# Three image pairs in turn through the text steps of a fused image and text kernel, and the identity turns inside them removed

## The chip, the cores and the metric

One core of a Trainium2 chip runs the whole kernel. The metric is the device time of one launch in microseconds, the median over repeated runs.

## The reference, cut to what matters

Three parts are computed, for a batch of 8.

An image filter, ten iterations on each of 8 images of 256 x 256, each iteration dependent on the one before:

```python
u = sigmoid(o / EPS)
for _ in range(MAXITER):                      # 10
    u_nabla = conv(u, nabla_w)                # differences down and across
    q = q - TAU * (u_nabla[:, 0] * vf1 + u_nabla[:, 1] * vf0)
    q = maximum(q, 0.0)
    Tq = conv([vf1 * q, vf0 * q], div_w)
    u = sigmoid((o - Tq) / EPS)
u1 = (o - Tq) / EPS
```

A text encoder of four layers on 8 sequences of 128 tokens, width 256: attention with 16 heads, projection, residual, layer norm, then a feed-forward of width 1024, residual, layer norm. Last, a fusion: each image's 256 rows and its 128 text rows form 384 tokens; they pass a norm, windowed attention with a sink (8 heads, 2 of keys), a residual, a norm, a feed-forward with squared relu, and a count of spikes over five steps, which is added.

## The kernel before, in words

The kernel is written by hand for each engine. SP, POOL (GpSimd), PE (TensorE), ACT (ScalarE) and DVE (VectorE) each have a list of steps in a fixed order, and semaphores join them. Nothing is scheduled by a program: the order of the calls inside `first_step`, `block_step`, `fuse_first`, `fuse_step`, `fuse_late` and `fuse_end` is the order on the engine, and it stands once for each engine.

Images are worked on in four pairs. A pair fills the 128 partitions with 4 rows of 256 in each (128 x 1024 f32). One iteration is twelve instructions of VectorE: `columns_apart` (L1718) and `rows_apart` (L1731) take differences of u, `columns_weighed` (L1724) and `rows_weighed` (L1737) weigh them, `advance_columns` (L1748) and `advance_rows` (L1753) move the state `q_st`, `flux_rows` and `flux_cols` (L1759, L1765) make p1 and p0, `divergence_columns`, `divergence_rows`, `divergence_both` (L1770 to L1780) take their divergence, and `divergence_out` (L1784) ends it. ScalarE's `filter_out` then makes the next u by a tanh (L1091) or, in a pair's last iteration, scales the result into `f_out` (L1097). Two small transfers by SP (`rows_below`) bring u's row of the neighbouring partition, which `rows_apart` waits for, and two (`rows_above`) bring p1's, which `divergence_rows` waits for. There is one buffer for u, one for q. Pairs 0 to 3 follow each other: all ten iterations of one, then the next.

Text is worked on in 16 blocks, four layers by four pairs of sequences. `block_step(a, f, ...)` joins the attention of block a and the feed-forward of block f = a - 1. On TensorE it runs `carry_attn` and `project_out(f)` (L644; it waits for `normalise`, L1798 on VectorE), `scores` (L605), `values` (L589), `turn_ffn` (L539; waits for the normed rows that ScalarE's `norm_attn`, L1146, makes from VectorE's `moments_attn`, L1802, and `shift_attn`, L1822), two `hold_clock` (L677: four transposes of the identity each, whose results nobody reads), then `turn_probs` (L615), `ff1` (L658), `attend`, `ff2` (L669), `turn_rden` (L635), `keys` and `queries` (L554). ScalarE does 32 exponentials with sums in a step (`exps`, L1104) and most copies out of PSUM. VectorE does four `head_max` (L1789) between the filter's instructions. `BLOCK_ITERS` gives each of the 16 steps two filter iterations, 32 in all; steps 0 to 4 of the fusion take the other eight, as `FUSE_ITERS = [2, 1, 2, 1, 2, 0, 0, 0]`.

The fusion goes sequence by sequence: `fuse_first`, four `fuse_step`, two `fuse_late`, `fuse_end`. Step n does the attention of n and the feed-forward of n - 1; on VectorE `tile_max` (L1969), `tile_normalise` (L1977), `residual` (L1987), `moments_y` and `count_spikes` stand between filter instructions. In what follows the step with a = LAST is the seam between text and fusion.

## Time and profile before

| | |
|---|---|
| median of 3 runs | 990.42 us (987.7 to 991.5) |
| profiled execution: time | 990.68 us |
| profiled execution: span | 988.9 us |
| busy TensorE, VectorE, ScalarE, GpSimd | 91%, 84%, 71%, 12% |
| chain that ended last, by engine | DVE 47%, PE 24%, ACT 18%, issue 8%, DMA 2%, POOL 1% |
| DMA engines, share of the span | 11.7% |

The span is the time from the first to the last instruction on the core. Busy time is the union of an engine's instructions, and a matmul's end is modelled, so TensorE's 91% is no measure of its array. The chain is followed back from the last instruction through whatever released each. A row of the timeline shows a group of like instructions: its start, its length, the engine and the line of the kernel, and in brackets the idle time before it with what ended it.

### The profile page before, as it was taken

How to read it: one execution, taken by the hardware profiler on the slowest of the kernel's cores; microseconds unless marked ns; L12 is line 12 of the kernel's file. 1: busy time of each engine (PE TensorE's matmuls, PEld its weight loads, DVE VectorE, ACT ScalarE, POOL GpSimd, SP SyncE). 2: the span in 40 equal slices, each digit the busy share in tenths (PEclk: the TensorE clock that was granted, in tenths of full speed). 3: DMA queues.
4: the chain of work that ended last, by engine and by line, in shares of the span. 5: the costliest groups of instructions: out<-in, count | busy, mean ns of one | idle time of the engine just before them, and what ended most of it. 6: DMA issues, size and time to landing. Idle time of an engine off the chain costs nothing.

```text
span 988.9 us, 18677 instructions
## 1 busy us (share of the span) xinstructions
PE 900.7 (91%) x6860; PEld 689.1 (70%) x6860; DVE 833.7 (84%) x1160; ACT 700.3 (71%) x2252; POOL 119.5 (12%) x147
## 2 busy tenths in 40 slices
PE   6599999999999999999999997989998998999997
PEld 5377767777777777777777775767675766767675
DVE  5989999999999999999999998887799599442543
ACT  2776877887877787887786775657767686766842
POOL 5201111101101101101101111001011111000000
PEclk8699999999999999999999999799999999999999
DMA  5312120121010211010220010000001000100000
GB/s 155 113 39 80 30 96 16 58 92 43 17 48 11 71 59 36 14 48 20 66 77 17 12 38 11 12 22 12 28 17 38 17 22 11 49 27 2 18 1 32
DMA packets 24923, 38.98 MB, mean 39 GB/s; under 512 B 4000, under 2 KB 20608, under 8 KB 23552
## 3 DMA queue, kind: packets, MB, share of 16 engines
q1 hardware_dynamic: 24448, 36.74, 11.7%
q0 software_dynamic: 384, 1.05, 0.5%
q8 instruction: 55, 0.90, 0.4%
q14 instruction: 36, 0.29, 0.1%
HBM read 22.21 MB, written 5.24 MB: 28 GB/s over the span
## 4 chain that ended last, share of the span: by engine, by line
DVE 47%; PE 24%; ACT 18%; issue 8%; DMA 2%; POOL 1%; SPq 0%; DVEq 0%; POOLq 0%; ACTq 0%
ACT prob L1104 8%; PE ps_t L865 6%; DVE f L1753 4%; DVE neg_max L1789 4%; PE ps_m L876 4%; DVE f L1780 4%; DVE f L1784 4%; DVE p L1765 4%; DVE f L1775 4%; ACT u L1091 3%; DVE f L1770 3%; DVE f L1718 2%; DVE f L1737 2%; DVE f L1748 2%; DVE f L1724 2%
## 5 line engine op out<-in xcount | busy, mean ns | idle before, releaser
L1104 ACT ACTIVATE prob<-ps_s,neg_max 128x128 f32<-128x128 f32 x512 | 181.7, 407 | 4.2 <-DVE neg_max L1789 4.2
L1104 ACT ACTIVATION_READ_ACCUMULATOR prob<-ps_s,neg_max 128x1 f32 x512 | 126.4, 248 | 0.0
L669 PE MATMUL ps_t<-w,hidT 128*128 128x256 f32 x512 | 125.7, 383 | 0.0
L1112 ACT ACTIVATE probT<-ps_t 128x512 f32<-128x512 f32 x128 | 80.8, 631 | 45.1 <-PE ps_t L615 29.8
L669 PEld LDWEIGHTS ps_t<-w,hidT 128*128 128x128 f32 x512 | 91.0, 190 | 12.1 <-issue 2.8
L615 PE MATMUL ps_t<-ident,prob 128*128 128x128 f32 x512 | 82.7, 286 | 13.0 <-ACT probT L1112 8.1
L865 PE MATMUL ps_t<-km,w_fc 128*128 128x384 f32 x256 | 91.5, 492 | 1.4 <-ACT km L1302 1.4
L615 PEld LDWEIGHTS ps_t<-ident,prob 128*128 128x128 f32 x512 | 59.9, 145 | 40.1 <-ACT prob L1104 19.8
L1789 DVE TENSOR_REDUCE neg_max<-ps_s 128x8 f32<-128x1024 f32 x64 | 77.4, 1212 | 1.2 <-PE ps_s L605 1.2
L1361 ACT ACTIVATE prob<-ps_s,neg_max 128x128 f32<-128x128 f32 x192 | 54.1, 376 | 26.1 <-DVE neg_max L1970 25.7
L658 PE MATMUL ps_t<-hT_f,w 128*128 128x256 f32 x256 | 65.2, 399 | 3.3 <-ACT hT_f L1116 3.3
L554 PE MATMUL ps_s<-hT_a,w_attn 128*128 128x256 f32 x256 | 67.2, 399 | 0.8 <-ACT hT_a L1131 0.8
L865 PEld LDWEIGHTS ps_t<-km,w_fc 128*128 128x128 f32 x256 | 46.2, 190 | 26.1 <-ACT km L1302 1.9
L876 PE MATMUL ps_m<-w_pr,o_all 128*128 128x256 f32 x256 | 63.8, 385 | 0.0
L658 PE MATMUL ps_y<-hT_f,w 128*128 128x256 f32 x256 | 60.6, 379 | 0.0
L1091 ACT ACTIVATE u<-f 128x1024 f32<-128x1024 f32 x36 | 38.1, 1059 | 30.4 <-DVE f L1784 30.4
L658 PEld LDWEIGHTS ps_t<-hT_f,w 128*128 128x128 f32 x256 | 49.5, 199 | 13.2 <-ACT hT_f L1116 6.6
L1718 DVE TENSOR_TENSOR f<-u 128x1024 f32<-128x1024 f32 x40 | 48.9, 1224 | 11.3 <-ACT u L1091 9.9
L1146 ACT ACTIVATE h<-ps_y,shift_a,rstd_a 128x256 f32<-128x256 f32 x32 | 16.4, 563 | 53.2 <-DVE shift_a L1822 53.2
L554 PEld LDWEIGHTS ps_s<-hT_a,w_attn 128*128 128x128 f32 x256 | 46.9, 198 | 9.1 <-issue 3.0
L1731 DVE TENSOR_TENSOR f<-u 128x1024 f32<-128x1024 f32 x40 | 48.9, 1222 | 4.3 <-DMA u<-u 4.0
L1780 DVE TENSOR_TENSOR f<-f 128x1024 f32<-128x1024 f32 x40 | 48.9, 1222 | 3.7 <-issue 0.3
(179 smaller groups left out, 2007.4 us busy)
## 6 DMA issues: line engine op xcount, KB each, us to landing
w<-in_w SPq DMA_DIRECT2D x8, 1024.0 KB, 5.0
u<-u SPq DMA_DIRECT2D x80, 63.0 KB
p<-p SPq DMA_DIRECT2D x80, 63.0 KB
w_attn<-in_w_attn SPq DMA_DIRECT2D x4, 768.0 KB, 4.7
out<-w SPq DMA_DIRECT2D x7, 384.0 KB, 2.6
o_all<-in_o SPq DMA_DIRECT2D x4, 512.0 KB, 4.2
...
```

The source lines that it names most:

```text
L554: last = mm(dst, w_attn[:, c, D * w + P * m:D * w + P * m + P], hT_a[:, k % 2, c], start=(c == 0), stop=(c == KC - 1))
L615: last = tr(ps_t[:, 1, P * hh:P * hh + P], prob[:, n % 2, 4 * half + hh], ident[:])
L658: last = mm(ff_banks[j % 2][:, D * (m % 2):D * (m % 2) + D], w1[:, c, P * m:P * m + P], hT_f[:, c], start=(c == 0), stop=(c == KC - 1))
L669: last = mm(ps_t[:, 0, D * t:D * t + D], hidT[:, m, P * t:P * t + P], w2[:, m], start=False, stop=(m == MC - 1), skip_group_check=True)
L865: last = mm(ps_t[:, m % 2, 0:TOK], w_fc[:, c, P * m:P * m + P], xn2T[:, c], start=(c == 0), stop=(c == KC - 1))
L876: last = mm(dst, hid_f[:, m, P * t:P * t + P], w_pr[:, m], start=(m == 0), stop=(m == MC - 1))
L1091: A(u[:, 0:RPP, 0:IMG], fa, ACT.Tanh, scale=0.25).then_inc(s["act_tanh"], 1)
L1104: last = A(prob[:, n % 2, hh], ps_s[n % 2][:, hh], ACT.Exp, scale=-1.0, bias=neg_max[:, n % 2, hh:hh + 1], accum_out=den)
L1112: A(probT[:, 4 * half:4 * half + 4].rearrange("p h k -> p (h k)"), ps_t[:, 1], ACT.Copy).then_inc(s["act_pT"], 1)
L1718: tt(fb, u[:, 0:RPP, 1:], u[:, 0:RPP, 0:IMG], ALU.subtract).then_inc(s["u_cols"], 1)
L1780: tt(fa, fa, fb, ALU.add).then_inc(s["div_rc"], 1)
L1789: dve.tensor_reduce(neg_max[:, n % 2], ps_s[n % 2][:], AX.X, ALU.min).then_inc(s["dve_max"], 1)
```

## The change

Iterations j = 0 to 29 now go round pairs 0, 1, 2 (`pair_of(j) = j % 3`), and 30 to 39 are pair 3's. Each of the three has its own u and its own q; buffers of the fusion (`qz`, `xn2`), unused during the text, serve for one of them. `divergence_out` writes into the pair's u, and the tanh is done there in place. The first step and the seam do one iteration, the fourteen between them two, and fusion steps 0 to 4 two each. `hold_clock` is no longer called in the text's `block_step`; four calls stay in the seam and three in `fuse_first`. The seam has its own `seam_step`. The calls are in another order on all engines, in the text, the seam and the fusion. SP asks for u's rows of the next iteration ahead of p1's of this one.

The diff, cut:

```diff
 
 BLOCKS = LAYERS * PAIRS
 LAST = BLOCKS - 1
-BLOCK_ITERS = [2, 2, 2, 2, 2, 2, 2, 2, 2, 2, 2, 2, 2, 2, 2, 2]
+BLOCK_ITERS = [1, 2, 2, 2, 2, 2, 2, 2, 2, 2, 2, 2, 2, 2, 2, 1]
 TEXT_ITERS = sum(BLOCK_ITERS)
-FUSE_ITERS = [2, 1, 2, 1, 2, 0, 0, 0]
+FUSE_ITERS = [2, 2, 2, 2, 2, 0, 0, 0]
 FUSE_MID = 4
-assert TEXT_ITERS >= ITERS * (PAIRS - 1) and TEXT_ITERS + sum(FUSE_ITERS) == ITERS * PAIRS and sum(FUSE_ITERS[:5]) == sum(FUSE_ITERS)
+RING = PAIRS - 1
+assert TEXT_ITERS == ITERS * RING and TEXT_ITERS + sum(FUSE_ITERS) == ITERS * PAIRS and sum(FUSE_ITERS[:5]) == sum(FUSE_ITERS)
+
+
+def pair_of(j):
+    return j % RING if j < TEXT_ITERS else RING
+
+
+def round_of(j):
+    return j // RING if j < TEXT_ITERS else j - TEXT_ITERS
+
+
+def former(j):
+    return j - RING if j < TEXT_ITERS else j - 1
+
+
+def ring_of(j):
+    return pair_of(j) % RING
 
...
-        u = sb("u", [P, RPP + 1, IMG + 1])
+        u_own = sb("u_own", [P, (RPP + 1) * (IMG + 1)])
+        u_third = sb("u_third", [P, (RPP + 1) * (IMG + 1)])
+        q_third = sb("q_third", [P, RPP, IMG])
+        qz = sb("qz", [P, 2, KC, TOK])
         f3 = sb("f3", [P, 3, RPP, IMG])
-        fa, fb, q_st = f3[:, 0], f3[:, 1], f3[:, 2]
+        fa, fb = f3[:, 0], f3[:, 1]
         p1 = sb("p1", [P, RPP + 1, IMG])
...
+        u_ring = [in_rows(u_own[:]), in_rows(qz[:].rearrange("p a c n -> p (a c n)")), in_rows(u_third[:])]
+        q_ring = [f3[:, 2], xn2[:].rearrange("p a t n -> p (a t n)")[:, 0:RPP * IMG].rearrange("p (r c) -> p r c", r=RPP), q_third[:]]
...
                 for i in range(its):
+                    if it + i + 1 < TEXT_ITERS and k:
+                        rows_below(it + i + 1)
                     rows_above(it + i)
                     if k == 0:
-                        (first_weights if i == 0 else first_ff_out)()
-                    if i == 1 and k < PAIRS - 1:
-                        load_images(k + 1).then_inc(s["l_img_rest"], 16)
+                        load_images(1)
+                        first_weights()
+                        first_ff_out()
+                        load_images(2)
+                        rows_below(it + i + 1)
+                    if it + i + 1 == TEXT_ITERS:
+                        rows_below(it + i + 1)
                     if i == 0 and k % PAIRS == PAIRS - 1 and l + 1 < LAYERS:
                         load_projections(l + 1)
                     if i == 0 and k % PAIRS == 0 and l:
                         load_out(l)
                     if i == 1 and k % PAIRS == 0 and l:
                         load_ff_in(l)
-                    rows_below(it + i + 1)
                     pair_done(it + i)
-                if its == 1 and k % PAIRS == 0 and l:
-                    load_ff_in(l)
                 if k % PAIRS == 0 and l:
                     load_ff_out(l)
+                if k == 1:
...
-            def block_step(a, f, it, its):
+            def block_step(a, f, it):
                 carry_attn(f)
                 project_out(f)
                 scores(a, 0)
                 values(a)
                 turn_ffn(f)
-                hold_clock(a)
-                hold_clock(a)
                 turn_probs(a, 0, 0)
                 ff1(f, 0)
+                ff1(f, 1)
                 turn_probs(a, 0, 1)
-                ff1(f, 1)
                 ff1(f, 2)
+                attend(a, 0)
                 turn_probs(a, 1, 0)
-                attend(a, 0)
                 scores(a, 1)
                 turn_probs(a, 1, 1)
                 ff1(f, 3)
+                attend(a, 1)
                 carry_ffn(f)
                 ff2(f, range(0, 1))
...
+            def seam_step(a, f, it):
+                carry_attn(f)
+                project_out(f)
+                scores(a, 0)
+                fuse_start()
+                values(a)
+                turn_ffn(f)
...
+                for _ in range(4):
+                    hold_clock(BLOCKS)
+                fuse_queries(0)
+                fuse_values(0)
...
             def first_tanh(pair):
-                A(u[:, 0:RPP, 0:IMG], o_all[:, pair], ACT.Tanh).then_inc(s["act_tanh"], 1)
+                j = pair if pair < RING else TEXT_ITERS
+                act.wait_ge(l_img[pair], 16)
+                if pair == RING:
+                    act.wait_ge(s["act_img"], 1)
+                elif pair:
+                    act.wait_ge(s["c_edge"], 2 * RING - 2)
+                A(u_ring[ring_of(j)][:, 0:RPP, 0:IMG], o_all[:, pair], ACT.Tanh).then_inc(s["act_tanh"], 1)
 
             def filter_out(it):
-                pair = it // ITERS
+                pair = pair_of(it)
+                w = u_ring[ring_of(it)][:, 0:RPP, 0:IMG]
                 act.wait_ge(s["dve_div"], it + 1)
-                if it % ITERS < ITERS - 1:
-                    A(u[:, 0:RPP, 0:IMG], fa, ACT.Tanh, scale=0.25).then_inc(s["act_tanh"], 1)
+                if round_of(it) < ITERS - 1:
+                    A(w, w, ACT.Tanh, scale=0.25).then_inc(s["act_tanh"], 1)
                 else:
-                    if pair + 1 < PAIRS:
-                        act.wait_ge(s["l_img_rest"], 16 * (PAIRS - 1))
-                        first_tanh(pair + 1)
                     act.wait_ge(s["st_img"], 16 * pair + 16)
-                    A(f_out[:], fa, ACT.Copy, scale=0.5).then_inc(s["act_img"], 1)
+                    A(f_out[:], w, ACT.Copy, scale=0.5).then_inc(s["act_img"], 1)
+                    if pair == 0:
+                        first_tanh(RING)
 
...
-            def block_step(a, f, it, its):
+            def block_step(a, f, it):
                 norm_attn(f)
                 exps(a, 0, 0)
                 ffn_in(f)
+                probs_out(a, 0, 0)
                 exps(a, 0, 1)
-                probs_out(a, 0, 0)
                 values_out(a)
                 hidden_out(f, 0)
+                exps(a, 1, 0)
                 probs_out(a, 0, 1)
...
             def columns_apart(it):
-                if it == ITERS:
-                    dve.wait_ge(s["l_img_rest"], 16 * (PAIRS - 1))
+                u = u_ring[ring_of(it)]
                 dve.wait_ge(s["act_tanh"], it + 1)
+                if it:
+                    dve.wait_ge(s["div_rc"], it)
                 tt(fb, u[:, 0:RPP, 1:], u[:, 0:RPP, 0:IMG], ALU.subtract).then_inc(s["u_cols"], 1)
 
...
-                stt(fa, o_all[:, it // ITERS], 4.0, fa, ALU.mult, ALU.subtract).then_inc(s["dve_div"], 1)
+                stt(u_ring[ring_of(it)][:, 0:RPP, 0:IMG], o_all[:, pair_of(it)], 4.0, fa, ALU.mult, ALU.subtract).then_inc(s["dve_div"], 1)
...
-            def block_step(a, f, it, its):
+            def block_step(a, f, it):
                 columns_apart(it)
+                rows_apart(it)
                 columns_weighed(it)
                 moments_attn(f)
                 head_max(a, 0)
                 shift_attn(f)
+                advance_columns(it)
+                rows_weighed(it)
+                advance_rows(it)
+                flux_rows(it)
+                flux_cols(it)
+                head_max(a, 1)
+                divergence_columns(it)
+                divergence_rows(it)
+                divergence_both(it)
+                divergence_out(it)
+                columns_apart(it + 1)
+                head_max(a, 2)
+                rows_apart(it + 1)
+                columns_weighed(it + 1)
+                head_max(a, 3)
+                rows_weighed(it + 1)
+                advance_columns(it + 1)
+                reciprocals(a, 0)
+                advance_rows(it + 1)
+                flux_rows(it + 1)
+                flux_cols(it + 1)
+                divergence_columns(it + 1)
+                moments_ffn(f)
+                divergence_rows(it + 1)
+                reciprocals(a, 1)
+                divergence_both(it + 1)
+                normalise(a, 0)
+                normalise(a, 1)
+                divergence_out(it + 1)
+                if f >= BLOCKS - PAIRS:
+                    norm_ffn_last(f)
+                if f < BLOCKS - PAIRS:
+                    shift_ffn(f)
+                restart()
+
+            def seam_step(a, f, it):
+                columns_apart(it)
+                moments_attn(f)
...
```

VectorE, from the attention's normalise of one text step to `shift_attn` of the next. L1798 is normalise, L1780 and L1784 the last two of an iteration, L1718 and L1724 the first two of the next, L1802 and L1805 the moments. Before:

```order
L1798 TENSOR_TENSOR attnT<-ps_m,rden 128x2x128
L1798 TENSOR_TENSOR attnT<-ps_s,rden 128x2x128
L1827 SCALAR_TENSOR_TENSOR shift<-mv,rstd 128x2
L1622 ISA
L1718 TENSOR_TENSOR f<-u 128x1024
L1724 TENSOR_TENSOR f<-f,vf 128x1024
L1802 BN_STATS stats_a<-ps_y 128x6 x2
L1805 BN_AGGR mv_a<-stats_a 128x2 x2
L1789 TENSOR_REDUCE neg_max<-ps_s 128x8
L1822 SCALAR_TENSOR_TENSOR shift_a<-mv_a,rstd_a 128x2
```

With the change, where L1897 is normalise, L1883 `divergence_out`, L1814 `columns_apart`, L1828 `rows_apart`, L1820 `columns_weighed`, and `qz`, `u_own` and `u_third` are the three u:

```order
L1897 TENSOR_TENSOR attnT<-ps_m,rden 128x2x128
L1897 TENSOR_TENSOR attnT<-ps_s,rden 128x2x128
L1883 SCALAR_TENSOR_TENSOR u_third<-o_all,f 128x4x256
L1926 SCALAR_TENSOR_TENSOR shift<-mv,rstd 128x2
L1717 ISA
L1814 TENSOR_TENSOR f<-u_own 128x1024
L1828 TENSOR_TENSOR f<-u_own 128x1024
L1820 TENSOR_TENSOR f<-f,vf 128x1024
L1901 BN_STATS stats_a<-ps_y 128x6 x2
L1904 BN_AGGR mv_a<-stats_a 128x2 x2
L1888 TENSOR_REDUCE neg_max<-ps_s 128x8
L1921 SCALAR_TENSOR_TENSOR shift_a<-mv_a,rstd_a 128x2
```

`divergence_out` has moved behind normalise, and `rows_apart` ahead of the moments: between normalise and moments there are now four instructions of 128 x 1024 where there were two.

TensorE, the same step, from `values` (L589) over `turn_ffn` (L539) and the identity turns (L677) to the first `ff1` (L658). Before:

```order
L589 MATMUL ps_m<-w_attn,hT_a 128x256 x4
L539 MATMUL ps_y<-ident,h 128x128 x4
L677 MATMUL ps_t<-ident 128x128 x8
L615 MATMUL ps_t<-ident,prob 128x128 x4
L658 MATMUL ps_t<-hT_f,w 128x256 x4
```

With the change (L633 `values`, L583 `turn_ffn`, L659 `turn_probs`, L702 `ff1`):

```order
L633 MATMUL ps_m<-w_attn,hT_a 128x256 x4
L583 MATMUL ps_y<-ident,h 128x128 x4
L659 MATMUL ps_t<-ident,prob 128x128 x4
L702 MATMUL ps_t<-hT_f,w 128x256 x4
L702 MATMUL ps_y<-hT_f,w 128x256 x4
```

The eight identity turns between the normed rows' transposes and those of the probabilities are gone, and the second group of probabilities comes after two `ff1`.

## Rows read from the trace of the kernel before

**Rows 1.** The page, TensorE's granted clock in 40 slices, tenths of full speed.
```profile
PEclk8699999999999999999999999799999999999999
```

**Rows 2.** Windows: stretch, length, busy (x) PE, PEld, DVE, ACT, POOL, clock, DMA, GB/s.
```profile
54.44:568.37 513.93, 479.79 (x3540) 376.54 (x3539) 501.00 (x594) 395.08 (x1440) 63.27 (x70) 1.00 0.14 44
568.37:610.82 42.45, 38.16 (x274) 30.20 (x273) 39.26 (x58) 29.79 (x105) 6.52 (x7) 0.96 0.08 29
610.82:662.85 52.03, 43.45 (x363) 33.61 (x365) 43.81 (x74) 29.46 (x73) 5.15 (x9) 0.87 0.03 9
662.85:705.22 42.37, 40.41 (x344) 29.99 (x336) 31.21 (x55) 30.82 (x77) 3.97 (x4) 1.00 0.07 23
705.22:752.72 47.50, 44.96 (x383) 32.41 (x384) 44.91 (x68) 33.74 (x83) 5.72 (x4) 0.96 0.07 20
752.72:794.84 42.12, 38.79 (x311) 28.48 (x309) 31.19 (x57) 29.59 (x74) 3.96 (x4) 1.00 0.09 29
794.84:841.96 47.12, 44.17 (x384) 31.88 (x385) 44.86 (x69) 33.72 (x83) 5.72 (x4) 1.00 0.08 29
```

**Rows 3.** Timeline of VectorE, one text step: start, length, line, op, [idle before].
```profile
309.11 0.41 DVE L1798 TENSOR_TENSOR attnT<-ps_s,rden 128x256 f32<-128x256 f32 x1
...
309.98 1.23 DVE L1718 TENSOR_TENSOR f<-u 128x1024 f32<-128x1024 f32 x1 [0.39 <-ACT u L1091]
311.24 1.23 DVE L1724 TENSOR_TENSOR f<-f,vf 128x1024 f32<-128x1024 f32 x1
312.38 0.75 DVE L1802 BATCH_NORM_STATS2 stats_a<-ps_y 128x6 f32<-128x256 f32 x2
...
314.57 0.16 DVE L1822 SCALAR_TENSOR_TENSOR shift_a<-mv_a,rstd_a 128x2 f32<-128x2 f32 x1
```

**Rows 4.** Timeline of TensorE, the same text step.
```profile
306.82 0.44 PE L635 MATMUL ps_s<-ident,rden_w 128*128 128x128 f32 x2
...
309.58 1.99 PE L644 MATMUL ps_y<-w_attn,attnT 128*128 128x256 f32 x8 [0.15 <-DVE attnT L1798]
...
315.84 0.66 PE L539 MATMUL ps_y<-ident,h 128*128 128x128 f32 x4 [1.27 <-ACT h L1146]
316.33 1.04 PE L677 MATMUL ps_t<-ident 128*128 128x128 f32 x8
...
318.15 1.99 PE L658 MATMUL ps_t<-hT_f,w 128*128 128x256 f32 x8 [0.25 <-ACT hT_f L1116]
...
329.21 0.66 PE L561 MATMUL ps_t<-ident,hT_r 128*128 128x128 f32 x4 [0.60 <-POOL hT_r L481]
...
346.13 1.99 PE L644 MATMUL ps_y<-w_attn,attnT 128*128 128x256 f32 x8 [0.15 <-DVE attnT L1798]
```

**Rows 5.** Timeline of ScalarE, the copy of the turned reciprocals.
```profile
307.46 0.42 ACT L1125 ACTIVATE rden<-ps_s 128x256 f32<-128x256 f32 x1
```

**Rows 6.** Timeline of TensorE, the last text step but one and the last.
```profile
535.67 0.66 PE L539 MATMUL ps_y<-ident,h 128*128 128x128 f32 x4 [2.31 <-ACT h L1146]
...
537.98 3.14 PE L658 MATMUL ps_t<-hT_f,w 128*128 128x256 f32 x8
...
574.24 0.93 PE L539 MATMUL ps_y<-ident,h 128*128 128x128 f32 x4 [2.31 <-ACT h L1146]
```

**Rows 7.** Windows, inside the last text step but one.
```profile
538.00:539.00 1.00, 1.00 (x4) 0.82 (x4) 0.97 (x2) 1.00 (x7) 0.00 (x0) 0.50 0.00 0
```

**Rows 8.** Timeline of VectorE, the first step.
```profile
38.10 2.35 DVE L1789 TENSOR_REDUCE neg_max<-ps_s 128x8 f32<-128x1024 f32 x2
...
53.56 0.41 DVE L1798 TENSOR_TENSOR attnT<-ps_s,rden 128x256 f32<-128x256 f32 x1
```

**Rows 9.** Timeline of VectorE, the last text step and the start of fusion.
```profile
566.47 0.41 DVE L1798 TENSOR_TENSOR attnT<-ps_s,rden 128x256 f32<-128x256 f32 x1
...
610.82 1.23 DVE L1731 TENSOR_TENSOR f<-u 128x1024 f32<-128x1024 f32 x1 [2.56 <-DMA u<-u]
```

**Rows 10.** Timeline of VectorE, fusion step 3, one iteration.
```profile
784.57 0.96 DVE L1987 TENSOR_TENSOR w<-ps_s,x 128x768 f32<-128x768 f32 x1 [5.53 <-PE ps_s L847]
```

641 lines of the change are left out of this document (322 added, 319 removed).

## The prediction

> **What bounds the kernel now.** I read the page first, then a table of stretches, then the three engines of one text step in order of time, and last the granted clock. The page shows TensorE at full clock almost throughout, with dips in slices 1, 2 and 26 alone [rows 1]. The table by stretches shows VectorE busy 501.00 of 513.93 us over fourteen text steps and TensorE busy 479.79 of it: two engines near their limit, so a bound has to be found inside one step [rows 2].
>
> A text step repeats every 36.55 us (309.58 to 346.13 on TensorE) [rows 4]. On VectorE the second normalise of attention starts at 309.11 and lets the next go at about 309.44; call that moment N [rows 3]. ScalarE's tanh keeps the next `columns_apart` back by 0.39 us; the dependent `columns_weighed` starts 1.26 us behind it, an independent instruction 1.14 us behind that; the moments start at 312.38, N + 2.94, and `shift_attn` at 314.57 [rows 3]. TensorE has waited for N (0.15 us), does the output projection, scores and values, then stands 1.27 us until the normed rows come at 315.84, N + 6.40. It fills the time from 316.33 on with eight identity turns (1.04 us), and after one group of transposes and 0.25 us reaches the first `ff1` at 318.15 [rows 4]. From there it is almost never idle: 0.60 us for GpSimd and 0.15 at the end. So the step is a loop through both engines: N, moments, ScalarE's norm, TensorE's long run, normalise. What is worth something is what shortens that loop.
>
> **The change, part by part.** Text steps, fourteen of them. Twelve filter instructions per iteration and two iterations per step stay. With three pairs in turn, no instruction waits for the tanh of the iteration just ended: 0.39 us less on VectorE. The new order also parts dependent neighbours; at 0.12 us each (1.26 against 1.14) about three per step are saved. VectorE alone would then need about 35.8 us instead of 36.55. The new work on ScalarE is none in a step; the tanh lies elsewhere. SP issues the same four small transfers per step, the one into u an iteration earlier, so its landing is no wait.
>
> The new order moves something else. Between N and the moments there now stand `divergence_out`, `columns_apart`, `rows_apart` and `columns_weighed`: four large instructions at 1.14 us and the small shift, 4.65 us, where 2.94 stood. From moments to the normed rows on TensorE the trace has 315.84 - 312.38 = 3.46 us [rows 3, 4], so the rows come at N + 8.1 instead of N + 6.4. Against that, normalise runs earlier against TensorE: the turn of the reciprocals at 306.82 is followed by ScalarE's copy of 0.42 us [rows 5] and a normalise of 0.41 us, some 1.3 us in all, while TensorE has 2.4 us of queries and carry before the projection. TensorE thus reaches it about 1.1 us behind N, and stands 8.1 - 1.1 - 5.0 = 2.0 us before the normed rows (5.0 is 309.58 to the end of values). Then 2.3 us to the first `ff1` (318.15 - 315.84), as before, for exps and the hidden rows end it. From `ff1` to the next projection there are 27.98 us less the waits that go (0.60, 0.15 and about 0.4 of restart and of a wait on a copy): 26.8. The loop is 8.1 + 2.3 + 26.8 - 1.1 = 36.1; I take 36.0. The removed turns (about 0.9 us) are worth nothing by themselves: the wait for exps and hidden rows stands in their place.
>
> **The price of the clock.** In two text steps of the trace TensorE stood 2.31 us for the normed rows [rows 6]. Both times its clock then fell from 2.4 to 1.2 GHz, with the identity turns there; 538 to 539 us has a granted clock of 0.50 [rows 7], while the stretch with gaps of 1.27 us has 1.00 [rows 2]. In the changed step 2.0 us of idle are followed by some 0.9 and 0.5 us more, which the identity turns filled in part: 3.4 us idle of about 4.3. This is emptier than what came before either fall. At half clock the first `ff1` group took 3.14 us against 1.99 as only its beginning was slow [rows 4, 6]; a fall costs between 1.15 us and twice that, and I take 1.3. Before the change it cost little, as TensorE then waited 0.6 to 0.8 us longer elsewhere; in the new order TensorE has no wait left behind `ff1`, so the 1.3 us lie on the loop. Step: 37.3 us. Fourteen make 522.2, and 1.5 for the last-layer norm on VectorE that now stands between N and the moments: 523.7 against 512.9, from the second normalise at 53.56 to the one at 566.47 [rows 8, 9]: **+10.8**.
>
> First step: it does one filter iteration instead of two. Head maxima waited at 38.10 behind filter work [rows 8]; they come some 1.7 us earlier, and one pair of key copies moves behind the reciprocals. The normalise at 53.56 moves by **-2.2** (0 to -4; the two added tanh instructions, 1.1 us each on ScalarE, lie where it waits for TensorE).
>
> Seam and first fusion step: the seam keeps one iteration of two (12 instructions, about 13.7 us of VectorE go) and becomes TensorE's: its gap of 2.31 us shrinks, as `ffn_in` stands ahead of exps. I take -3. In the fusion step the wait of 2.56 us for u's rows goes [rows 9], for pair 3's tanh is made during the text; the first maxima come some 4 us earlier against the step before. Part of it is given back, for VectorE was busy 43.81 of the 52.03 us and the two iterations stay [rows 2]. Together **-5.5** (-2 to -9).
>
> Fusion steps 1 to 4: the two iterations land in steps 1 and 3, which VectorE could afford with 5.53 us idle at one place and 42.12 us in all [rows 2, 10]. Steps with two iterations took 47.50 and 47.12 us on VectorE, of which busy 44.91 and 44.86 [rows 2]. Four of them lie between 179.6 (all waits gone) and 189; I take 46.1 each, 184.4 against 179.1 (42.37 + 47.50 + 42.12 + 47.12): **+5.3**. TensorE was busy 40.41 and 38.79 us in the steps with one iteration and has room [rows 2]. Orders of the last fusion steps: 0, plus or minus 1.5, TensorE full in both.
>
> Sum: -2.2 + 10.8 - 5.5 + 5.3 = +8.4. The profiled execution took 990.68 us (span 988.9 and 1.8 around it), 0.3 above the median of 990.42: **999 us**.
>
> **Rivals.** *The clock holds* (ends faster). For it: gaps of 1.27 us brought no fall (1.00 over fourteen steps, to two digits), and the new one (2.0) is under the 2.31 that did; the later idle pieces are broken by turns. Then the text is 14 x 36.0 + 1.5 = 505.5, -7.4, fusion +3.3: -2.2 - 7.4 - 5.5 + 3.3 = -11.8, **979 us**. It decides if the clock reads 1.00 between 90 and 530 us in the new profile. The Trainium skill (TensorE: Matmul & The Clock Gate, HAM oscillation) blames longer idle gaps between bursts of matmuls than any text step here has; by that rule this rival's time would come. The trace does not agree at the two gaps of 2.31 us.
>
> *The clock falls in some steps only*: half the price, 6.5 us in the text less 14 x 0.6 of the shorter loop; with the other terms about 0: **989 us**, range 985 to 993.
>
> *VectorE's second iteration in every fusion step breaks the fusion chain*: each maximum queues behind filter work, TensorE idles 3 us a step, falls to half clock (0.96 in the stretch from 705.22 shows a beginning [rows 2]) and two steps become 50 us: 8 more than forecast, **1007 us**.
>
> *The rotation does nothing*: should the halo of u still be late, the 2.56 us stay and the seam gains 3; this lies inside the range.
>
> **How the numbers follow.** Forecast case 0.43, clock holds 0.32, some steps 0.18, broken fusion 0.07. Likeliest case alone: 994 to 1004. Runs differ by 0.4%, so 0.5%, 5 us, is what can be told from no change: 985.5 to 995.4 is the same. Slower: 0.43 x 0.85 + 0.07 + a little of the third = 0.45. Faster: 0.32 x 0.85 + 0.18 x 0.15 = 0.30. Same: 0.25. The range must reach the clock-holds case: 977 to 1005.
>
> **What would show it.** Right: text steps of 37 to 37.6 us with a clock of about 0.95, TensorE's idle before `L583` (the normed rows) 1.7 to 2.2 us, VectorE waiting about 1.5 us a step on ScalarE's reciprocals; fusion steps of 45.5 to 46.5 us on VectorE. The clock step is wrong if the granted clock is 1.00 over the text; the loop is wrong if steps are under 35.8 or if VectorE has no wait while the clock dips. The fusion term is wrong if steps 1 and 3 stay at 42 us.

## The result, and the profile after

The changed kernel takes 987.16 us (median of 20 runs, 985.44 to 989.35) against 991.53 us (20 runs) before: a ratio of 0.9957, 95% interval 0.9944 to 0.9970. It is 0.43% faster; the interval excludes no change, though the difference is smaller than 0.5%, below which the prediction spoke of the same time. The forecast was 999 us and slower; the value lies inside the range, but on the other side of no change. The profiled execution took 988.04 us with a span of 986.0, against 990.68 and 988.9.

First the page of the changed kernel: the granted clock in 40 slices and the chain that ended last.

```profile
PEclk8799999999999999999999999999999999999999
...
PE 57%; DVE 25%; ACT 9%; issue 8%; DMA 1%; POOL 1%; DVEq 0%; another core or an unknown queue 0%; POOLq 0%; ACTq 0%
```

A 9 is nine tenths or more. The dip at the first fusion step [rows 1] is gone; the falls in the text are too short for a slice of 25 us to show and are read from the windows below (0.96 for the text). The chain runs through TensorE for 57% (24% before) and through VectorE for 25% (47%).

The windows of the changed kernel (columns as in [rows 2]): first step, text, seam with the first fusion step, fusion steps 1 to 4, tail; then two single text steps.

```profile
0.00:50.36 50.36, 33.10 (x215) 25.60 (x216) 24.57 (x44) 24.93 (x93) 16.00 (x39) 0.83 0.53 152
50.36:568.09 517.73, 476.22 (x3417) 375.29 (x3417) 498.69 (x589) 393.38 (x1437) 77.97 (x70) 0.96 0.13 41
568.09:652.25 84.16, 75.30 (x626) 58.58 (x626) 72.32 (x125) 58.83 (x178) 11.27 (x16) 1.00 0.08 28
652.25:831.77 179.52, 169.46 (x1384) 119.92 (x1385) 173.89 (x264) 128.90 (x310) 12.68 (x16) 0.99 0.08 25
831.77:986.00 154.23, 142.28 (x1100) 102.63 (x1100) 62.52 (x139) 95.33 (x238) 5.21 (x10) 0.99 0.06 21
308.07:345.33 37.26, 34.31 (x245) 27.00 (x245) 35.73 (x42) 28.25 (x104) 5.59 (x5) 0.95 0.18 62
345.33:381.32 35.99, 32.74 (x245) 25.83 (x245) 35.55 (x42) 28.14 (x104) 5.41 (x5) 1.00 0.10 33
```

| stretch (from one event to the same event) | before | after | measured | forecast |
|---|---|---|---|---|
| start to second normalise of the first step | 53.56 | 50.36 | -3.2 | -2.2 |
| from there fourteen text steps, to the second normalise of the last | 512.91 | 517.73 | +4.8 | +10.8 |
| last text step's second normalise to the x2 turn of fusion step 1 | 93.75 | 84.16 | -9.6 | -5.5 |
| fusion steps 1 to 4 | 175.88 | 179.52 | +3.6 | +5.3 |
| tail | 152.8 | 154.2 | +1.4 | 0 |

The seam begins at the second normalise of the last text step (566.47 before, 568.09 after); some of the expectations below call this event the second normalise of the seam. The x2 turn (`turn_x2`) is TensorE's transposes of the rows that the fusion's feed-forward takes in. The measured column adds up to the -2.9 us of the spans. So the text did become slower, as forecast, and everything else together took it back.

VectorE's timeline of one text step of the changed kernel:

```profile
308.07 0.42 DVE L1897 TENSOR_TENSOR attnT<-ps_s,rden 128x256 f32<-128x256 f32 x1 [0.90 <-ACT rden L1199]
308.41 1.22 DVE L1883 SCALAR_TENSOR_TENSOR u_third<-o_all,f 128x1024 f32<-128x1024 f32 x1
309.54 0.16 DVE L1926 SCALAR_TENSOR_TENSOR shift<-mv,rstd 128x2 f32<-128x2 f32 x1
309.61 1.22 DVE L1814 TENSOR_TENSOR f<-u_own 128x1024 f32<-128x1024 f32 x1
310.75 1.22 DVE L1828 TENSOR_TENSOR f<-u_own 128x1024 f32<-128x1024 f32 x1
311.88 1.22 DVE L1820 TENSOR_TENSOR f<-f,vf 128x1024 f32<-128x1024 f32 x1
313.01 0.76 DVE L1901 BATCH_NORM_STATS2 stats_a<-ps_y 128x6 f32<-128x256 f32 x2
...
315.20 0.16 DVE L1921 SCALAR_TENSOR_TENSOR shift_a<-mv_a,rstd_a 128x2 f32<-128x2 f32 x1
...
345.33 0.42 DVE L1897 TENSOR_TENSOR attnT<-ps_s,rden 128x256 f32<-128x256 f32 x1 [0.89 <-ACT rden L1199]
```

Four image operations and the shift stand between normalise and moments. With N 0.33 us behind the start of the normalise, as in [rows 3], the moments start at N + 4.61 (4.65 forecast, 2.94 before) and the rows reach TensorE at 316.47, N + 8.07 (8.1 forecast). At the end VectorE waits 0.90 us for the copy of the reciprocals. TensorE in the same step, whose clock fell, and then in the next, whose clock did not:

```profile
316.47 0.66 PE L583 MATMUL ps_y<-ident,h 128*128 128x128 f32 x4 [1.96 <-ACT h L1220]
317.87 0.66 PE L659 MATMUL ps_t<-ident,prob 128*128 128x128 f32 x4 [0.74 <-ACT prob L1178]
318.78 3.37 PE L702 MATMUL ps_t<-hT_f,w 128*128 128x256 f32 x8 [0.26 <-ACT hT_f L1190]
321.94 2.24 PE L702 MATMUL ps_y<-hT_f,w 128*128 128x256 f32 x8
```

```profile
353.74 0.66 PE L583 MATMUL ps_y<-ident,h 128*128 128x128 f32 x4 [1.96 <-ACT h L1220]
355.14 0.66 PE L659 MATMUL ps_t<-ident,prob 128*128 128x128 f32 x4 [0.74 <-ACT prob L1178]
356.05 1.99 PE L702 MATMUL ps_t<-hT_f,w 128*128 128x256 f32 x8 [0.25 <-ACT hT_f L1190]
357.88 1.89 PE L702 MATMUL ps_y<-hT_f,w 128*128 128x256 f32 x8
```

Ahead of the turn of the normed rows TensorE stands 1.96 us in both (forecast 2.0), then 0.74 and 0.26 us. In the first of the two steps shown the two `ff1` groups take 3.37 and 2.24 us, in the second 1.99 and 1.89: 1.73 us more. Of these 1.27 reach the loop (37.26 us against 35.99), with clocks of 0.95 and 1.00 in the windows above. The lengths of the fourteen steps are 36.04, then 37.26 or 37.27 six times, 36.70 to 37.14 four times, 35.99 twice, and 38.42 for the last, which also carries the last-layer norm. The granted clock falls in twelve of the fourteen, at half clock for about 4 us each time.

### The profile page after: what moved, and what is told of

It is laid out like the page before. It is cut to its first block, busy times and chain, and to the rows that moved or that the text cites. A ratio compares the mean times of both kernels' runs of the same rounds, so it can differ in the third digit from the quotient of the medians.

```text
span 986.0 us, 18482 instructions
## 1 busy us (share of the span) xinstructions
PE 896.4 (91%) x6740; PEld 682.0 (69%) x6740; DVE 832.0 (84%) x1160; ACT 701.4 (71%) x2252; POOL 123.1 (12%) x151
## 4 chain that ended last, share of the span: by engine, by line
PE 57%; DVE 25%; ACT 9%; issue 8%; DMA 1%; POOL 1%; DVEq 0%; another core or an unknown queue 0%; POOLq 0%; ACTq 0%
PE ps_t L713 11%; PE ps_t L702 7%; PE ps_t L932 6%; PE ps_t L659 5%; PE ps_y L702 5%; ACT prob L1178 3%; PE ps_s L598 3%; PE ps_m L943 3%; DVE f L1820 2%; DVE neg_max L1888 2%; DVE f L1828 2%; PE ps_s L671 2%; PE ps_s L649 2%; PE ps_s L879 2%; PE ps_m L671 2%
## 5 line engine op out<-in xcount | busy, mean ns | idle before, releaser
L713 PE MATMUL ps_t<-w,hidT 128*128 128x256 f32 x512 | 119.1, 380 | 0.0
L713 PEld LDWEIGHTS ps_t<-w,hidT 128*128 128x128 f32 x512 | 93.3, 190 | 10.6
L659 PE MATMUL ps_t<-ident,prob 128*128 128x128 f32 x512 | 83.0, 286 | 15.4 <-ACT prob L1178 11.3
L659 PEld LDWEIGHTS ps_t<-ident,prob 128*128 128x128 f32 x512 | 59.8, 145 | 36.4 <-ACT prob L1178 20.9
L702 PE MATMUL ps_t<-hT_f,w 128*128 128x256 f32 x256 | 79.5, 466 | 3.9 <-ACT hT_f L1190 3.9
L702 PEld LDWEIGHTS ps_t<-hT_f,w 128*128 128x128 f32 x256 | 56.8, 233 | 16.8 <-ACT hT_f L1190 7.4
L702 PE MATMUL ps_y<-hT_f,w 128*128 128x256 f32 x256 | 62.0, 386 | 0.0
L2072 DVE TENSOR_REDUCE rmax<-ps_s 128x4 f32<-128x512 f32 x48 | 32.8, 683 | 28.6 <-PE ps_s L879 28.6
L702 PEld LDWEIGHTS ps_y<-hT_f,w 128*128 128x128 f32 x256 | 49.5, 198 | 7.1
L518 POOL TENSOR_TENSOR hT_r<-hT_f,cols 128x512 f32<-128x512 f32 x16 | 28.6, 1784 | 194.1 <-DVE u_third L1883 64.3
L943 PEld LDWEIGHTS ps_m<-w_pr,o_all 128*128 128x128 f32 x256 | 45.6, 190 | 7.0 <-issue 0.4
```

The costliest lines, as they stand in the source:

```text
L659: last = tr(ps_t[:, 1, P * hh:P * hh + P], prob[:, n % 2, 4 * half + hh], ident[:])
L702: last = mm(ff_banks[j % 2][:, D * (m % 2):D * (m % 2) + D], w1[:, c, P * m:P * m + P], hT_f[:, c], start=(c == 0), stop=(c == KC - 1))
L713: last = mm(ps_t[:, 0, D * t:D * t + D], hidT[:, m, P * t:P * t + P], w2[:, m], start=False, stop=(m == MC - 1), skip_group_check=True)
L943: last = mm(dst, hid_f[:, m, P * t:P * t + P], w_pr[:, m], start=(m == 0), stop=(m == MC - 1))
L2072: link(dve.tensor_reduce(rmax[:, hb], quad[hb].rearrange("p (h k) -> p h k", h=4), AX.X, ALU.max))
```

## The experiments

All medians stand beside the kernel before on the same chip, whose own median lay between 990.3 and 991.9 us. One call of `hold_clock` is four identity transposes; the experiments move two calls at a time, which the expectations call two turns or a pair of turns. The lengths of steps and the numbers of falls are those of one profiled execution of each kernel.

### The clock in the text steps

**turns_in_gap**, in TensorE's `block_step`:

```diff
                 values(a)
+                hold_clock(a)
+                hold_clock(a)
                 turn_ffn(f)
```

> The changed kernel with two identity turns (8 transposes, some 1 us at full clock) in each text step ahead of turn_ffn, where TensorE stands idle for 1.96 us. My theory: the text step of the changed kernel has two lengths, 36.0 us where the granted clock stays at 2.4 GHz and 37.1 to 37.3 us where it falls to 1.2 GHz right behind that idle time; with the turns the idle time is 0.9 to 1.1 us, the clock stays up in all steps, each is 36.0 us because VectorE has no idle time left in it, and the text (second normalise of the first step to that of the last) is 505 to 507 us instead of 517.7: about 975.5 us in all. Rival A: the clock falls for what TensorE does behind turn_ffn, not for the idle time ahead of it; then the steps stay at 37.3 and the time at 988. Rival B: the turns hold turn_ffn back; then the normed rows are late and a step is longer than 37.3, above 990.

Measured: 984.06 us, ratio 0.9897 (0.9861 to 0.9933). The clock falls in six of the twelve full text steps between the first and the last; those are 37.2 to 37.3 us, the other steps 36.0 to 36.3. It falls in the last text step too (39.21 us). TensorE in a fallen step of this kernel:

```profile
310.25 1.04 PE L721 MATMUL ps_t<-ident 128*128 128x128 f32 x8
312.39 0.66 PE L583 MATMUL ps_y<-ident,h 128*128 128x128 f32 x4 [1.10 <-ACT h L1222]
...
314.69 3.60 PE L702 MATMUL ps_t<-hT_f,w 128*128 128x256 f32 x8 [0.26 <-ACT hT_f L1192]
```

The idle time ahead of the turn is down from 1.96 to 1.10 us and the clock still falls behind it (3.60 us for the first `ff1` group). My theory as it was written falls: the idle time ahead of `turn_ffn` is at most a part of the cause.

**turns_back**, the same two lines behind `turn_ffn(f)`, as the kernel before has them.

> The changed kernel with the two identity turns back where the kernel before had them, behind turn_ffn. The idle 1.96 us ahead of turn_ffn stays, what follows it (0.74 and 0.26 us idle) is filled. If the idle time ahead of turn_ffn decides, the clock falls as often as without them and the time stays at 988 (within 3 us). If the activity behind decides, the clock stays up, steps of 36.0 us and 975.5 us. In between: it falls in some of the steps.

Measured: 979.24 us, 0.9878 (0.9832 to 0.9925). The idle 1.96 us stand unchanged, yet six full steps are 36.0 us and the six in which the clock falls are 36.6 to 36.9; it falls in the last as well (38.23 us). So turns ahead of the rows and turns behind them leave the same number of falls in these two executions; a fall costs 1.27 us with the former and 0.65 to 0.9 with the latter. Which place is worth more in total is not shown: the runs lie at 980.27 to 986.54 us with the turns ahead and at 977.69 to 985.45 with the turns behind, and their intervals overlap. What follows the turn of the rows counts, however, and not only what precedes it.

**turns_both**, two lines ahead and two behind.

> The changed kernel with two identity turns ahead of turn_ffn and two behind it in each text step. Each pair alone left the clock to fall in six of thirteen steps (a fallen step cost 1.28 us with the turns ahead, 0.77 with those behind). Theory as it stands now: what lowers the clock is the sum of idle time around turn_ffn, both ahead and behind, so both pairs together hold it in all steps: 36.0 us each, and 6 x 0.77 less than with the pair behind, 979.2 - 4.6 = 974.5 us. Rival: half clock comes every so often whatever is filled in (the first loads, the seam); then the time stays at 979 to 984.

Measured: 975.11 us, 0.9833 (0.9811 to 0.9855). Windows of text, seam with first fusion step, fusion steps 1 to 4, tail:

```profile
50.15:554.44 504.29, 480.96 (x3641) 387.23 (x3641) 496.72 (x589) 392.76 (x1437) 77.67 (x70) 1.00 0.13 42
554.44:639.69 85.25, 76.50 (x626) 59.83 (x625) 72.40 (x126) 59.04 (x178) 11.58 (x17) 0.98 0.08 27
639.69:819.10 179.41, 169.42 (x1385) 120.07 (x1385) 173.82 (x264) 128.85 (x310) 12.67 (x16) 0.99 0.09 25
819.10:972.20 153.10, 140.72 (x1100) 101.61 (x1100) 62.38 (x139) 95.16 (x238) 5.21 (x10) 0.99 0.06 21
```

The text reads 1.00 and takes 504.29 us: all twelve full steps but one (36.34) are 35.98 to 36.00 us. Against the 517.73 us of the changed kernel, 13.4 us in the text are what four calls in each step are worth: the clock, since TensorE's work is the same but for these sixteen transposes, which lie in time that it otherwise waits. The two calls that the change took out give 8.6 of them back (509.13 us of text in turns_back); the two ahead of the rows never stood in the kernel before.

**before_no_turns**, the kernel before with its two `hold_clock` lines in `block_step` taken out.

> The kernel before with only the two identity turns of each text step taken out. There the idle time ahead of turn_ffn is 1.27 us, and behind it some 1.0 to 1.3 us would be idle that the turns filled. If the idle time ahead of turn_ffn has to be near 2 us to bring half clock, nothing changes: 990 to 992. If the turns carried the clock, it falls in most of the 14 text steps, 1.0 to 1.3 us each: 1003 to 1008. If they only stood in the way of turn_probs: 1 to 3 us faster.

Measured: 994.96 us, 1.0014 (0.9990 to 1.0038): no difference told. The clock does fall in seven of the fourteen text steps (with the turns in the last alone [rows 7]), and after them at about 575 to 582 and 619 to 630 us, but the first thirteen text steps are 36.1 to 36.9 us (36.05 to 36.67 with the turns) and the whole text takes 513.06 us (512.91). The branch of 1003 to 1008 us missed on the price of a fall: the turns did carry the clock there too, but a fall cost nothing. In a step without a fall TensorE waits further on:

```profile
329.62 0.66 PE L561 MATMUL ps_t<-ident,hT_r 128*128 128x128 f32 x4 [0.60 <-POOL hT_r L481]
```

In a fallen step (163.81 to 200.34 us) the same transposes come at 184.54 with no wait before them, and the step is 36.53 us long as against 36.54. So the removal of the two calls makes no difference that can be told alone, and costs 8 us with the new orders (turns_back against the changed kernel). The parts of this change have no prices of their own.

### The order of VectorE

**moments_early**, in VectorE's `block_step`:

```diff
                 rows_apart(it)
-                columns_weighed(it)
                 moments_attn(f)
+                columns_weighed(it)
                 head_max(a, 0)
                 shift_attn(f)
```

> The changed kernel with VectorE's moments of the attention rows one image operation earlier (columns_weighed of 1.13 us goes behind them), no turns anywhere. The rows are normed 1.1 us earlier, TensorE's idle time ahead of turn_ffn is 0.8 to 0.9 us instead of 1.96. If that idle time is what drops the clock: clock 1.00 in the text, steps of 36.0 us, text 505 to 507 us, about 975.5 us in all. If the missing turns are what drops it: no change in clock, and since VectorE's work is the same, a time within 2 us of 988.

Measured: 987.12 us, 0.9941 (0.9921 to 0.9962), the idle time 1.83 us instead of the 0.8 expected, the steps as in the changed kernel. The edit did not do what I meant, so it decides nothing about the clock. VectorE and GpSimd of this kernel:

```profile
349.80 0.25 DVE L1904 BATCH_NORM_AGGREGATE mv_a<-stats_a 128x2 f32<-128x6 f32 x2
349.96 1.19 DVE L1820 TENSOR_TENSOR f<-f,vf 128x1024 f32<-128x1024 f32 x1
...
352.20 0.15 DVE L1921 SCALAR_TENSOR_TENSOR shift_a<-mv_a,rstd_a 128x2 f32<-128x2 f32 x1
```

```profile
350.12 1.08 POOL L499 TENSOR_TENSOR var_eps_a<-mv_a,eps_c 128x2 f32<-128x2 f32 x1 [5.79 <-DVE mv_a L1904]
351.29 0.69 POOL L501 TENSOR_TENSOR rstd_a<-var_eps_a,pow_half 128x2 f32<-128x2 f32 x1
```

The moments are ready at 350.05, but the shift still stands behind the product and the maximum and starts at 352.20. Moreover GpSimd's sum of two numbers per partition, started beside the product of two SBUF operands, took 1.08 us; in the changed kernel, beside the maximum over PSUM, its mean is 0.194 us. The Trainium skill (SBUF - State Buffer, two separate sides) states that VectorE's operations with two SBUF inputs and GpSimd's take turns on a shared pair of ports, the loser waiting for the whole operation; the trace agrees: GpSimd's sum, started at 350.12, ends at 351.20, just after the product's end at 351.15.

**weigh_late**: the changed kernel with `columns_weighed(it)` behind `shift_attn(f)`, so that nothing stands between moments and shift but the maximum.

> The changed kernel with columns_weighed of the first iteration behind the moments, the maximum and the shift of the attention rows, no turns. In the run with the moments alone ahead of it the row statistics came 1.3 us earlier but the shift only 0.13 us, as it stood behind an image operation and GpSimd's sum of mv_a took 1.08 instead of 0.20 us beside that operation. Here nothing stands between: the shift and the maximum are 1.1 us earlier, idle time ahead of turn_ffn 0.8 us. If that idle time is one half of the cause, as with the turns ahead of turn_ffn: clock falls in about six steps, 984 us; if only the activity behind turn_ffn decides: 986 to 988.

Measured: 976.79 us, 0.9845 (0.9822 to 0.9868), without a single turn in the text; 7 us better than expected. Windows of one step whose clock fell and of one whose clock did not, then TensorE, the first two rows in the former and the last in the latter:

```profile
339.05:375.10 36.05, 34.23 (x245) 26.99 (x245) 35.56 (x42) 28.26 (x104) 5.60 (x6) 0.95 0.12 44
411.15:447.20 36.05, 32.82 (x245) 25.87 (x245) 35.57 (x43) 28.15 (x104) 5.60 (x6) 1.00 0.12 37
```

```profile
346.32 0.66 PE L583 MATMUL ps_y<-ident,h 128*128 128x128 f32 x4 [0.83 <-ACT h L1220]
...
348.62 3.58 PE L702 MATMUL ps_t<-hT_f,w 128*128 128x256 f32 x8 [0.25 <-ACT hT_f L1190]
...
427.70 0.65 PE L671 MATMUL ps_m<-probT,v 128*32 128x128 f32 x16 [1.09 <-ACT probT L1186]
```

The clock falls in three of the full text steps and the last, and the first `ff1` group takes 3.58 us in this one, but the step is 36.05 us long all the same. The other two fallen ones are 36.11 and 36.39. The rows reach TensorE 1.1 us earlier (0.83 us idle). That slack stands as the wait of 1.09 us for the copy of the probabilities in the step that did not fall; in the fallen step shown this wait is gone. This is the lesson of before_no_turns from the other side: what a fall costs depends on whether TensorE is late behind it.

**weigh_late_turns**: this order and the two turns behind `turn_ffn`.

> The same order of VectorE with the two identity turns behind turn_ffn, as the kernel before had them. Idle time 0.8 us ahead, none behind: by the sum of idle times the clock holds in all steps, and since VectorE's work sets the step, each is 36.0 us: 973 to 975 us, the same as with both pairs of turns. If the clock fell only in the run with both orders of the transposes, because of VectorE's lateness, this is faster than both pairs by over 2 us.

Measured: 976.35 us, 0.9850 (0.9826 to 0.9874). The clock holds in every full text step, and the steps stay at 36.04 to 36.06 us. A clock that holds where a fall was already absorbed is worth nothing.

**ring_old_orders**: the changed kernel with the bodies of `block_step` of the kernel before on TensorE, ScalarE and VectorE (turns included).

> The changed kernel (three pairs in turn, its iteration counts, its seam and fusion orders) with the text step's orders of the kernel before on TensorE, ScalarE and VectorE, the two identity turns behind turn_ffn included. It separates the rotation from the new orders. Only two instructions of image work (1.13 and 1.26 us) stand there between the last normalise and the moments, so the idle time ahead of turn_ffn is 0.8 us or less and the clock holds. If the rotation alone frees VectorE of its waits: steps of 36.0 to 36.1 us and 973 to 977 us, as fast as the versions with new orders and mended clock. If the new orders were needed for that (the reciprocals and exponentials late): steps of 36.5 us as before, 981 to 984. Slower than that if a wait for a pair's neighbour rows stands in the way.

Measured: 976.60 us, 0.9845 (0.9822 to 0.9867); steps of 36.02 us, 0.79 us idle ahead of the turn, no fall in a full text step. The rotation, with the old text orders, takes a text step from 36.55 to 36.02 us. The new text orders without the turns then lose 10.6 us (987.16), and with the same two calls of turns they are not ahead either (979.24 us in turns_back). Only with all four calls are they level with it: 975.11 us in turns_both, with intervals that overlap.

### What a text step of 36.0 us is bound by

The three kernels that follow leave one product of the filter out, but for one element, so they do less than the changed kernel must; each was executed once.

**both_less_vector**: turns_both, and in VectorE's second iteration

```diff
-                columns_weighed(it + 1)
+                dve.wait_ge(s["u_cols"], it + 2)
+                tt(fb[:, 0:1, 0:1], fb[:, 0:1, 0:1], vf[:, 1, 0:1, 0:1], ALU.mult).then_inc(s["u_cols_v"], 1)
```

> Both pairs of turns, and the product of the column differences with the velocity field in the second iteration of each text step made on one element instead of 1024 (that part of the computation is left out). If VectorE's own work sets the step of 36.0 us, each of 14 steps is 1.07 us shorter (the operation's 1.13 less some 0.06): 34.9 us, about 960 us in all, and VectorE shows no wait at the second normalise. If TensorE's chain is as long as VectorE's, part of it comes back as a wait of VectorE on rden ahead of the second normalise, and the steps stay at 35.3 to 36.0.

Measured: 976.67 us. The 1.07 us come back as waits of VectorE, 0.15 us at its first normalise and 0.90 at its second, and the steps stay at 36.00:

```profile
372.00 0.42 DVE L1901 TENSOR_TENSOR attnT<-ps_s,rden 128x256 f32<-128x256 f32 x1 [0.90 <-ACT rden L1203]
...
406.67 0.42 DVE L1901 TENSOR_TENSOR attnT<-ps_m,rden 128x256 f32<-128x256 f32 x1 [0.15 <-ACT rden L1203]
```

**late_less_vector**: the same cut in weigh_late_turns.

> The run with one product of VectorE on one element instead of 1024 kept its steps of 36.0 us and showed a wait of 0.90 us on rden instead: there VectorE's row of work and the loop over the normalise, the moments, the turn of ffn and TensorE's work behind it are equally long. Here the same product is left out of the version with columns_weighed behind the moments and the turns behind turn_ffn (the second iteration's product of column differences is left out of the computation), so the loop through TensorE is 1.1 us shorter too. If two equal loops are the bound: 34.9 to 35.1 us a step, idle 0.8 us ahead of turn_ffn, about 962 us in all. If TensorE's work alone is 36.0 us long whatever VectorE does: steps of 36.0 and 976 us.

Measured: 976.54 us and steps of 36.06. The first branch fell. But TensorE's work alone is not the bound either; it waits 0.83 us ahead of the turn and 1.09 us for the copy of the probabilities, as it already does in weigh_late_turns, where nothing is left out (first row TensorE, then ScalarE, same kernel):

```profile
318.78 0.65 PE L671 MATMUL ps_m<-probT,v 128*32 128x128 f32 x16 [1.09 <-ACT probT L1188]
```

```profile
316.74 0.37 ACT L1180 ACTIVATE prob<-ps_s,neg_max 128x128 f32<-128x128 f32 x1 [1.70 <-DVE neg_max L1890]
```

**late_less_vector_max**: that kernel with `head_max(a, 1)` one operation earlier, ahead of `flux_cols(it)`.

> As the run with the rows early and one product of the second iteration left out (on one element instead of 1024), and the maximum of the second half of the scores one image operation earlier. There TensorE waited 1.09 us on the copy of the probabilities, which ScalarE makes behind exponentials that waited 1.70 us on that maximum. If that is the third path of 36.0 us: the wait of 1.09 us is gone, steps of 34.9 to 35.1 us, 962 us in all. If still another path is as long: steps of 36.0, and the wait shows at another place, to be named.

Measured: 967.12 us, steps of 35.47 to 35.48. The wait of 1.09 us is gone. VectorE's second normalise waits 0.42 us (296.87 to 332.35 is one step), and TensorE now waits 0.48 us for GpSimd:

```profile
296.87 0.42 DVE L1899 TENSOR_TENSOR attnT<-ps_s,rden 128x256 f32<-128x256 f32 x1 [0.42 <-ACT rden L1201]
...
332.35 0.42 DVE L1899 TENSOR_TENSOR attnT<-ps_s,rden 128x256 f32<-128x256 f32 x1 [0.42 <-ACT rden L1201]
```

```profile
318.42 0.66 PE L605 MATMUL ps_t<-ident,hT_r 128*128 128x128 f32 x4 [0.48 <-POOL hT_r L518]
```

This fits three paths of one length in the step of 36.0 us: VectorE's own row of work, the loop moments - norm - turn - `ff1` - normalise, and the loop second maximum - exponentials - copy of the probabilities - TensorE. Shortening the first, the first and second, or (in fill_late_max below) the second and third gave nothing; with all three shortened by 1.1 us the step gave 0.55, and a fourth wait, for GpSimd's `hT_r`, came up. The first and third together were not run, so that the second is as long as the others is argued and not shown.

### The seam and the fusion

**before_seam_one**: the kernel before with one iteration moved.

```diff
-BLOCK_ITERS = [2, 2, 2, 2, 2, 2, 2, 2, 2, 2, 2, 2, 2, 2, 2, 2]
+BLOCK_ITERS = [2, 2, 2, 2, 2, 2, 2, 2, 2, 2, 2, 2, 2, 2, 2, 1]
-FUSE_ITERS = [2, 1, 2, 1, 2, 0, 0, 0]
+FUSE_ITERS = [2, 2, 2, 1, 2, 0, 0, 0]
```

> The kernel before with one of its image iterations moved from the seam step to fusion step 1 (as the change does with its own): 31 in the text, 9 behind. My term for the seam and the first fusion step was -5.5 us and the changed kernel showed -9.6; fusion steps 1 to 4 cost +3.6. If the iteration that leaves the seam is what gained there: from the second normalise of the seam to fusion step 1 86 to 88 us instead of 93.75, fusion step 1 to 2 up by 2 to 3 us, in all 986 to 988. If the gain came from the rotation (no wait on one pair's own tanh and neighbour rows) or from the clock in the seam: no change there beyond 2 us, and the time stays at 990 to 993.

Measured: 990.63 us, 0.9990 (0.9970 to 1.0009). Seam with first fusion step, and fusion steps 1 to 4:

```profile
566.22:652.48 86.26, 75.55 (x626) 58.23 (x625) 71.55 (x125) 56.93 (x173) 10.26 (x16) 1.00 0.05 16
652.48:833.40 180.92, 168.14 (x1385) 122.34 (x1385) 159.98 (x251) 126.10 (x310) 21.09 (x16) 0.98 0.08 24
```

-7.5 us in the first and +5.0 in the second. The first includes the clock, 1.00 here and 0.92 before over that stretch; what of the 7.5 is clock and what is VectorE's work was not parted. The iteration in the seam costs 7.5 us with it and in the old orders of the fusion 5.0: a move worth 2.5 at most, which the total shows as no difference.

**old_first_fusion**: turns_both with `fuse_first` of the kernel before on the three engines.

> Both pairs of turns in the text (975.1 us; 85.25 us from the second normalise of the seam to fusion step 1), and the first fusion step on TensorE, ScalarE and VectorE in the orders of the kernel before. If the new orders of that step gave the 2.1 us that the iteration moved out of the seam leaves open: 87 to 88 us there and 977 us in all. If the rotation or chance gave them: 85 to 86 us and 975. More than 3 us slower would mean that orders count for more here than any single term.

Measured: 979.36 us, 0.9878 (0.9843 to 0.9914).

```profile
554.86:644.25 89.39, 79.94 (x627) 62.14 (x626) 72.67 (x125) 57.76 (x176) 8.83 (x16) 0.94 0.08 26
```

89.39 us against 85.25, with clocks of 0.94 and 0.98. But 1.2 of the 4.1 us lie in the seam, whose orders are the same in both: it takes 37.54 us here, with a fall of the clock, and 36.38 in turns_both. Weigh_late_turns, where the first fusion step has its new orders, shows the same 37.54 us in the seam, so that fall is not the work of the old orders. Behind the seam the step is 51.85 against 48.87 us: the new orders of this step give 3.0 us with their clock, which is near the 2.1 that were open.

**old_fusion_steps**: the same for `fuse_step`.

> Both pairs of turns in the text, and fusion steps 1 to 4 in the orders of the kernel before, each with two iterations. New orders: 179.4 us for the four steps. The kernel before paid 175.9 for six iterations and 180.9 for seven, so if nothing but the number of iterations counts, eight take 184 to 186 us and the whole 979.5 to 982. If the old orders are as good: 179 to 181 and 975 to 977.

Measured: 981.98 us, 0.9915 (0.9885 to 0.9945).

```profile
640.29:824.56 184.27, 170.13 (x1385) 123.03 (x1385) 173.81 (x263) 125.95 (x309) 22.86 (x16) 0.97 0.08 25
```

184.27 us, as expected, against 179.41: the new orders of the fusion steps give 4.9 us, and without them the two added iterations would have cost 8.4.

### A version that beats both kernels

**fill_more**: turns_both, `range(3)` to `range(6)` for the turns in `fuse_first`, and six more calls behind its `fuse_values(1)`, where TensorE otherwise stands 3.40 us ahead of the x2 turn.

> Both pairs of turns in the text, and turns in the two places where half clock was left: six instead of three ahead of the first tile's probabilities in the first fusion step (1.62 us idle), and six behind that step's last projection (3.40 us idle ahead of the turn of x2). If idle time is the cause in each place, the clock holds from the first step to the end of the tail; a fall costs up to 1.3 us where TensorE is late, so 972.5 to 974.5 us instead of 975.1. If the work behind is VectorE's anyway: 975, no change. If the turns block the turn of x2: above 976.

Measured: **972.39 us** (five runs, 972.03 to 973.90), 0.9810 (0.9791 to 0.9829). Seam with first fusion step, and fusion steps 1 to 4:

```profile
554.91:639.07 84.16, 79.37 (x662) 62.48 (x661) 72.28 (x126) 58.92 (x178) 11.60 (x17) 1.00 0.08 28
639.07:817.17 178.10, 167.84 (x1385) 118.90 (x1385) 173.41 (x264) 129.00 (x310) 12.69 (x16) 1.00 0.08 25
```

1.1 us less than turns_both in the first stretch and 1.3 in the second, where half clock had stood at about 603 to 607 and 641 to 645 us. From the end of the first step to 968 us no window of 1 us is at half clock.

**fill_late_max**: fill_more with `columns_weighed(it)` behind the shift and `head_max(a, 1)` ahead of `flux_cols(it)`, nothing left out.

> The version with turns in the text, in the first fusion step and behind it (972.4 us), with columns_weighed behind the moments and the second maximum one image operation earlier, nothing left out. VectorE's own row of work is 36.0 us long, so the step can't be shorter: 972 to 973 us, no gain, if that row is complete (no idle time in it). Slower than 974 if the maximum stalls VectorE on TensorE's scores.

Measured: 974.51 us (971.22 to 975.85), 0.9840 (0.9813 to 0.9866); not told apart from fill_more. Steps of 36.02 us: with nothing left out of VectorE's row, the shorter loops are worth nothing.

## Why the prediction was wrong, point by point

- **The loop was right.** Idle time ahead of the turn of the rows: 2.0 forecast, 1.96 measured. Step with a full clock: 36.0, measured 35.99; text with a full clock 505.5, measured 504.29 in turns_both. That the new order, not the rotation, moves the rows back was shown by ring_old_orders (0.79 us idle).
- **The clock term was right in kind and too large in sum.** A fallen step was 37.3 forecast and 37.27 measured. The step that failed is "fourteen make 522.2": two steps did not fall, four lost only 0.7 to 1.15 us, and the first full step needs only 34.43 us with a full clock, so its fall left 36.04. The term of +10.8 measured +4.8. The value of 987 us lies in the rival "falls in some steps only" (985 to 993), which had 0.18. That it came out there is luck in part: twelve of fourteen fell, where it counted half, and its own sum is wrong. With the other terms (-2.2, -5.5, +5.3) its 6.5 - 14 x 0.6 adds up to -4.3, which is 986 us, and not to about 0 and 989.
- **Why the fall is dear here** was half seen. The prediction said that no wait is left behind `ff1` to take it up; weigh_late and before_no_turns show falls that cost nothing where there is slack. But I named the later idle pieces only beside the gap of 2.0 us; turns_back shows that filling these two alone saves five of the twelve falls and makes most of the others cheaper.
- **The rival in which the clock holds** (979 us) fell. The Trainium skill (TensorE: Matmul & The Clock Gate, HAM oscillation) blames longer gaps between bursts of matmuls than the 1.96 us that stand in twelve of these steps. The runs do not agree with it: the clock fell with idle pieces of 1.96, of 1.10 and of 0.83 us ahead of the turn.
- **The seam and the first fusion step** were the second mis-sized term, -5.5 for -9.6. The seam itself gave 2.3 us (38.67 to 36.39) where -3 was forecast; the first fusion step gave 7.3 where the forecast leaves -2.5. The step of the prediction that failed is "part of it is given back": I had left out that the clock of 0.87 in the first fusion step [rows 2] would come back when the seam's iteration goes. Moving that iteration alone gave 7.5 us over both, with the clock at 1.00; how much of it is the clock stays open. The new orders of `fuse_first` had no price at all in the forecast and give about 3.0.
- **Fusion steps 1 to 4**: +5.3 for +3.6. I took the length of the old steps with two iterations. Two errors partly cancel here: with the old orders the two iterations cost 8.4 us and not 5.3, and the new orders, which I gave nothing, take 4.9 off. The steps were 43.9, 44.9, 45.2 and 45.5 us on TensorE, shorter than the 45.5 to 46.5 that were to be seen on VectorE.
- **First step** -2.2 for -3.2, inside its bounds. The same code of this step takes 49.1 to 52.0 us in the other kernels that share it, so the miss of 1.0 us is not told from scatter. **Tail** 0 for +1.4, inside: kernels without a fall at 834 to 838 us have 153.1 there, so 1.1 of the 1.4 is one more fall of the clock.
- **VectorE's wait** was 0.90 us a fallen step where 1.5 stood in the list of signs.

The misses are 6.0 in the text, 4.1 in the seam, 1.7 in the fusion and 1.0 in the first step, less 1.4 in the tail: 11.4 us, which but for rounding is the whole distance from +8.4 to -2.9. All but the tail lean one way: I priced the harm of each new order and the gain of almost none. The sign of the forecast went wrong by the two large misses: the text cost +4.8 and not +10.8, and the seam with the first fusion step gave back 9.6 and not 5.5.
